# A four-layer transformer kernel: context transferred ahead of the first weights, layer 1 attention without zero blocks, a new order of steps

### Which function is being tuned?

```python
x = x + tanh(g_xattn[0]) * L0_xattn(layernorm(x), ctx, ...)    # 32 heads of 128, 4 kv heads; keys and values of [ctx, x]
x = x + tanh(g_ffn[0])   * L0_ffn(layernorm(x), ...)           # dynamic int8 quantisation, two quantised products
x = x + tanh(g_xattn[1]) * L1_xattn(layernorm(x), ctx, ctx, position_ids, src_mask, ...)
x = x + tanh(g_ffn[1])   * L1_ffn(...)                         # base product and weighted LoRA experts
x = x + tanh(g_xattn[2]) * L2_xattn(...)                       # 16 heads of 96, 4 kv heads
x = x + tanh(g_ffn[2])   * L2_ffn(...)                         # top-2 LoRA experts
x = x + tanh(g_xattn[3]) * L3_xattn(...)                       # autocorrelation by Fourier transforms
x = x + tanh(g_ffn[3])   * L3_ffn(...)                         # gate, up and down products

def L1_xattn(query, key, value, position_ids, src_mask, Wq, Wk, Wv, Wo):   # 32 heads of 128, 8 kv heads
    q, k, v = (t @ W, by heads)                                # keys and values of ctx alone: 64 keys a batch
    q = q * cos + rotate_half(q) * sin                         # k the same
    scores = where(src_mask == 0, -1e9, q @ k.T / sqrt(128))
    x = softmax(scores) @ v
    return x @ Wo
```

### Which lines change?

The input x and the identity come in one transfer, the context is sent ahead of the first weight tile, and the gates come later. The first value product waits for halves of its tile and takes the low parts of the weights last. In layer 1 the probabilities lie in 64-wide blocks with both batches side by side, so two transposes serve a group instead of four, and each batch's value product contracts over its own 64 rows into a PSUM bank of its own; the second of these banks is score bank 1, so all scores of layer 1 use bank 0. The zeroing of the blocks is gone. The lists of steps are anew.

```diff
+def score_bank(step):
+    return "s%d" % (step[2] % 2 if step[1] != 1 else 0)
...
-    if kind == "BLANK":
-        return dict(pool=["blank"])
...
-        return me("v", "dve", "lo")
+        return {o: ("dve", step, "lo") for o in (("v", "s1") if step[1] == 1 else ("v",))}
...
-START = """LN:a0 LO TURN:a0 WARM:q1:8:9 hi TURN:ctx HI LO lo SPREAD:ctx LO WARM:q1:5:103 lo hi LO WARM:q1:7:102 hi LO HI VALUES:0:0 hi
-    VALUES:0:1 LO HI"""
+START = """LO LO WARM:q1:12:103 LO LN:a0 TURN:a0 LO TURN:ctx SPREAD:ctx hi HI WARM:q1:14:9 hi VALUES:0:0 HI HI VALUES:0:1"""
...
-    HI LO hi HI lo GAIN0 lo HI WO:0:5 HI LO hi HI hi ROPE PV:0:7 hi lo lo hi WO:0:6 hi hi KROPE:0 WO:0:7 VALUES:1:0 hi lo OUT:0 lo
-    VALUES:1:1 hi hi hi"""
-FEED0 = """LN:f0 QUANT0 hi LO KROPE:1 KEYS:1:1 BLANK QTURN0:0 HI QTURN0:1 HI LO WARM:p:2:105 GATE0 HI WARM:p:20:104 QUANT0I QTURN0:2 LO
-    DOWN0 KTURN:0 hi"""
+    WO:0:4 LO HI LO LO WO:0:5 hi PV:0:6 PTURN:0:7 hi LO ROPE GAIN0 PV:0:7 WO:0:6 hi KROPE:0 lo lo WO:0:7 OUT:0 HI"""
+FEED0 = """LN:f0 KTURN:0 QUANT0 KEYS:1:1 LO HI LO VALUES:1:0 lo HI KROPE:1 QTURN0:0 QTURN0:1 GATE0 hi QUANT0I HI VALUES:1:1 QTURN0:2 LO hi
+    KTURN:1 lo DOWN0 WARM:p:14:104 LO"""
...
-INPUTS = [("x", D, F32, 0), ("ident", P, F32, 0), ("ctx", D, F32, 1), ("gates", 16, F32, 1), ("pos", P, I32, 8),
+INPUTS = [("x_ident", D + P, F32, 0), ("ctx", D, F32, 0), ("gates", 16, F32, 8), ("pos", P, I32, 8),
...
+                if lay == 0 and h == 0:
+                    bank_free(step, o)
+                    w = splitv[tile_at[tile] % SPLIT_SLOTS]
+                    by_halves(bank[o][:, 0:n], rows, [[w[:, a, k * n:(k + 1) * n] for a in range(2)] for k in range(KC)],
+                              **halves(tile), passes=((0, 0), (1, 0), (0, 1))).then_inc(pe_done, one(step, "made"))
+                    return
...
-                for t in range(G):
+                for t in range(G // 2 if lay == 1 else G):
                     mm = pe.transpose(bank["p"][:, t * P:(t + 1) * P], prob[g % 2][:, t * P:(t + 1) * P], ident[:, :])
...
+                if lay == 1:
+                    bank_free(step, "s1")
+                    for b in range(BC):
+                        own = slice(b * S, (b + 1) * S)
+                        mm = pe.matmul(values_out(1, hd)[:, b, :], V[own, kv * P:kv * P + hd], PT[own, 0:n], start=True, stop=True)
+                    mm.then_inc(pe_done, one(step, "made"))
+                    return
                 for b in range(BC):
-                    v0 = kv * P if lay == 1 else b * G * hd + kv * hd
+                    v0 = b * G * hd + kv * hd
                     mm = pe.matmul(bank["v"][0:hd, b * n:(b + 1) * n], V[:, v0:v0 + hd], PT[:, b * n:(b + 1) * n],
                                    start=True, stop=True)
...
-                copy(PT[:, :], bank["p"][:, :], step, "out")
+                n = G * S if lay == 1 else G * P
+                copy(PT[:, 0:n], bank["p"][:, 0:n], step, "out")
...
-            def blank(step):
-
-                pool.wait_ge(dve_done, at("dve", ("DOWN0",), "x"))
-                for i in range(2):
-                    ins = pool.memset(prob[i][:, :], 0.0)
-                ins.then_inc(pool_done, one(step, "blank"))
```

More of the change, by code:

```diff
@@ L212, in banks @@
     if kind == "SCORES":
[L213 removed]
+        return me(score_bank(step), "act", "exp")
     if kind == "PTURN":
@@ new lines @@
+LAYER0 = """QUERIES:0:0 hi HI QUERIES:0:1 lo lo lo QTURN:0:0 LO lo HI KEYS:0:0 QTURN:0:1 hi hi hi KEYS:0:1 QUERIES:0:2 HI hi lo lo lo hi lo
+    SCORES:0:0 SCORES:0:1 QTURN:0:2 GATES QUERIES:0:3 SCALE:0:0 QUERIES:0:4 lo lo QTURN:0:3 lo SCALE:0:1 PTURN:0:0 HI SCORES:0:2
+    QTURN:0:4 HOT SCALE:0:2 QUERIES:0:5 lo PV:0:0 HI LO PTURN:0:1 hi SCORES:0:3 hi hi lo QTURN:0:5 lo QUERIES:0:6 HI LO PV:0:1
+    PTURN:0:2 HI SCALE:0:3 SCORES:0:4 LO lo hi HI hi LO WO:0:0 QUERIES:0:7 lo SCALE:0:4 PV:0:2 QTURN:0:6 KEYS:1:0 lo HI HI lo
+    PTURN:0:3 SCORES:0:5 HI lo LO WO:0:1 PV:0:3 PTURN:0:4 HI SCALE:0:5 HI SCORES:0:6 hi QTURN:0:7 LO SCALE:0:6 MASK WO:0:2 PV:0:4
+    PTURN:0:5 lo LO lo hi lo lo hi WO:0:3 PV:0:5 HI SCORES:0:7 lo PTURN:0:6 LO LO hi lo LO lo LO HI LO hi HI SCALE:0:7 LO LO lo
+    WO:0:4 LO HI LO LO WO:0:5 hi PV:0:6 PTURN:0:7 hi LO ROPE GAIN0 PV:0:7 WO:0:6 hi KROPE:0 lo lo WO:0:7 OUT:0 HI"""
@@ new lines @@
+FEED0 = """LN:f0 KTURN:0 QUANT0 KEYS:1:1 LO HI LO VALUES:1:0 lo HI KROPE:1 QTURN0:0 QTURN0:1 GATE0 hi QUANT0I HI VALUES:1:1 QTURN0:2 LO hi
+    KTURN:1 lo DOWN0 WARM:p:14:104 LO"""
+LAYER1 = """LN:a1 hi HI TURN:a1 HI LO QROPE:0 LO QUERIES:1:0 QROPE:1 QUERIES:1:1 LO hi hi HI QTURN:1:0 HI hi QUERIES:1:2 HI SCORES:1:0 lo hi
+    QUERIES:1:3 QTURN:1:1 SCALE:1:0 HI QROPE:2 hi LO SCORES:1:1 hi LO PTURN:1:0 QUERIES:1:4 SCALE:1:1 QROPE:3 QTURN:1:2 PV:1:0 hi HI
+    SCORES:1:2 HI LO SCALE:1:2 QROPE:4 hi PTURN:1:1 WO:1:0 QTURN:1:3 PV:1:1 SCORES:1:3 LO QROPE:5 hi lo PTURN:1:2 QUERIES:1:5 hi
+    QTURN:1:4 QUERIES:1:6 HI SCALE:1:3 QROPE:6 LO HI PV:1:2 QTURN:1:5 SCORES:1:4 QUERIES:1:7 PTURN:1:3 LO SCALE:1:4 HI HI HI
+    QTURN:1:6 SCORES:1:5 LO QROPE:7 SCALE:1:5 WO:1:1 PV:1:3 PTURN:1:4 SCORES:1:6 WO:1:2 LO LO LO SCALE:1:6 GAIN2 QTURN:1:7 hi PV:1:4
+    PTURN:1:5 LO HI SCORES:1:7 LO LO hi SCALE:1:7 WO:1:3 PV:1:5 LO HI PTURN:1:6 HI HI HI HI LO HI HI WO:1:4 hi PV:1:6 PTURN:1:7 HI
+    LO HI LO HI LO hi lo WO:1:5 PV:1:7 LO HI LO WO:1:6 LO WO:1:7 OUT:1 FOLD1 WARM:v:3:107 lo hi LO"""
@@ new lines @@
+FEED1 = """LN:f1 TURN:f1 lo HI HI hi LORA1 HI lo LOGIT1 SCORE1 COEF1 lo BASE1 HTURN1 BASE1LO HI UP1 WARM:v:15:106 hi hi hi ADD1"""
+LAYER2 = """LN:a2 LO TURN:a2 hi lo hi QUERIES:2:0 LO LO VALUES:2:0 KEYS:2:0 HI HI hi LO KEYS:2:1 HI hi lo QTURN:2:0 HI lo VALUES:2:1 lo hi
+    hi lo lo QUERIES:2:1 hi SCORES:2:0 QTURN:2:1 lo SCALE:2:0 QUERIES:2:2 HI SCORES:2:1 lo LO QTURN:2:2 PTURN:2:0 hi QUERIES:2:3 LO
+    SCALE:2:1 PV:2:0 PTURN:2:1 HI QTURN:2:3 SCORES:2:2 LO SCALE:2:2 PV:2:1 LO HI SCORES:2:3 WO:2:0 PTURN:2:2 hi HI LO SCALE:2:3
+    WO:2:1 PV:2:2 PTURN:2:3 LO HI HI LO lo hi hi PV:2:3 LO HI LO LO WO:2:2 HI LO WO:2:3 OUT:2"""
@@ new lines @@
+FEED2 = """LN:f2 lo CONTEXT3:0 BIAS2 HI TURN:f2 lo CONTEXT3:1 ROUTE2 BASE2 BASE2LO lo lo HTURN2 ADD2 HI"""
+MIX = """LN:a3 CONTEXT3:2 CONTEXT3:3 FORWARD3:0 FORWARD3:1 INVERSE3:0 hi hi TOP3:0 CONTEXT3:4 SUMS3:0 hi REST3:0 NORM3:0 INVERSE3:1
+    PICK3:0 WTURN3:0 TOP3:1 SUMS3:1 REST3:1 NORM3:1 PICK3:1 MIX3:0 lo hi HI WTURN3:1 hi RESULT3:0 MIX3:1 lo hi RESULT3:1
+    WARM:v:3:109 SUM3"""
+FEED3 = """LN:f3 TURN:f3 LO GATE3:0 LO hi HI GATE3:1 HTURN3:0 LO LO HI GATE3:2 HI hi LO GATE3:3 HTURN3:1 LO hi HTURN3:2 LO GATE3:4 lo hi HI
+    LO HTURN3:3 GATE3:5 lo lo lo HI HI hi DOWN3:0 HTURN3:4 DOWN3:1 HTURN3:5 lo DOWN3:2 HI lo HI lo ADD3 HI HI"""
@@ L462, in build @@
         QT = [sb("QT%d" % i, BC * G * S, F32, inner) for i in range(2)]
-        prob = [sb("prob%d" % i, BC * (G // 2 * P + S), F32, inner) for i in range(2)]
+        prob = [sb("prob%d" % i, G * P, F32, inner) for i in range(2)]
         PT = sb("PT", G * P, F32, inner)
@@ L492, in build @@
         bank = {n: ctx.enter_context(nc.psum_tensor("bank_" + n, [P, BANK], F32))
-                for n in ("q0", "q1", "t", "s0", "s1", "p", "v", "o")}
+                for n in ("q0", "q1", "t", "s0", "p", "o")}
+        value_banks = ctx.enter_context(nc.psum_tensor("bank_vs", [P, 2 * BANK], F32))
+        bank["v"], bank["s1"] = value_banks[:, 0:BANK], value_banks[:, BANK:2 * BANK]
         zTv = hid[:, :].rearrange("p (a k c) -> p a k c", a=2, k=KC)[:, :, :, S:3 * S]
@@ L589, in halves, with by_halves @@
                 return dict(w_hi=[at("act", ("HI", i, h), "hi") for h in range(2)], w_lo=[at("dve", ("LO", i, h), "lo") for h in range(2)])
-            def by_halves(out, rows, columns, w_hi, w_lo, lhs_hi=None, lhs_lo=None):
+            def by_halves(out, rows, columns, w_hi, w_lo, lhs_hi=None, lhs_lo=None, passes=((0, 0), (0, 1), (1, 0))):
                 n = len(rows)
                 pe.wait_ge(act_done, w_hi[0])
-                for a, b in ((0, 0), (0, 1), (1, 0)):
+                for a, b in passes:
                     for k in range(n):
@@ L604, in by_halves @@
                                 pe.wait_ge(act_done, lhs_hi)
-                        mm = pe.matmul(out, rows[k][a], columns[k][b], start=a == b == k == 0, stop=a == 1 and k == n - 1)
+                        mm = pe.matmul(out, rows[k][a], columns[k][b], start=a == b == k == 0, stop=(a, b) == passes[-1] and k == n - 1)
                 return mm
@@ L705, in values @@
                 tokens(lay)
-                w, w_lo = tile_hi(tiles_of(step)[0][0])
+                tile = tiles_of(step)[0][0]
                 o, n = "s%d" % h, G * HD[lay]
+                rows = [[ctxTv[:, a, k, :] if lay == 1 else keys_of[:, a, k, h, :] for a in range(2)] for k in range(KC)]
+                if lay == 0 and h == 0:
[4 more added lines that the diff above has]
+                    return
+                w, w_lo = tile_hi(tile)
                 bank_free(step, o)
```

(19 more changed lines are left out.)

52 lines of the change are left out of this document (15 added, 37 removed).

### What does the profiler show before the change?

One profiled execution on the slowest core, in us unless ns is written; L12 is line 12 of the kernel. 1 busy time (PEld: TensorE's weight loads), 2 busy tenths in 40 slices (PEclk: granted clock), 3 DMA queues, 4 the chain that ended last, 5 costly groups with the idle time before them and its releaser, 6 DMA issues.

```text
span 315.4 us, 4535 instructions; the slowest of 8 cores (309.0 to 315.4 us)
## 1 busy us (share of the span) xinstructions
PE 294.9 (93%) x1586; PEld 250.6 (79%) x1586; DVE 244.5 (78%) x379; ACT 199.8 (63%) x382; POOL 59.8 (19%) x50
## 2 busy tenths in 40 slices
PE   1999999999999997999999999999998887899997
PEld 1889988888888895878888888788996665478886
DVE  2476699769599887898979789656466798798993
ACT  2576799678774494458878685334488952564650
POOL 0000013221442322048424210000014102110000
PEclk9998898898899889899999999989999999999999
DMA  5999999999938956579974949634853598303000
GB/s 172 303 323 343 338 346 331 356 317 315 295 138 238 328 181 213 171 220 261 314 256 138 275 150 285 201 104 163 259 168 134 170 264 285 133 2 100 0 3 33
DMA packets 11111, 68.04 MB, mean 216 GB/s; under 512 B 1360, under 2 KB 1744, under 8 KB 4048
## 3 DMA queue, kind: packets, MB, share of 16 engines
q1 hardware_dynamic: 11088, 67.74, 66.6%
HBM read 67.47 MB, written 0.26 MB: 215 GB/s over the span
## 4 chain that ended last, share of the span: by engine, by line
PE 85%; DVE 4%; ACT 4%; DMA 3%; POOL 2%; issue 1%; SPq 0%; POOLq 0%; ACTq 0%; DVEq 0%
PE bank_q L623 23%; PE bank_o L623 22%; PE bank_s L623 7%; PE bank_s L759 5%; PE bank_q L605 5%; PE bank_v L780 5%; DMA ctx_sb<-in_ctx 3%; PE bank_t L738 3%; PE bank_p L768 3%; PE bank_p L642 2%; PE bank_v L642 1%; POOL prob L1590 1%; ACT split L1015 1%; ACT prob L1086 1%; PE bank_q L642 1%
## 5 line engine op out<-in xcount | busy, mean ns | idle before, releaser
L1209 DVE TENSOR_TENSOR split<-raw,split 128x1024 fp32r<-128x1024 f32 (+4 forms) x94 | 147.2, 1584 | 8.3 <-ACT split L1015 8.2
L1015 ACT ACTIVATE split<-raw 128x1024 fp32r<-128x1024 f32 (+5 forms) x99 | 120.8, 1249 | 12.4 <-PE bank_o L623 6.7
L623 PE MATMUL bank_o<-split,OT 128*128 128x512 f32 (+1 forms) x240 | 61.9, 410 | 0.0
L623 PE MATMUL bank_q<-split,hid 128*128 128x512 f32 (+1 forms) x240 | 60.1, 400 | 0.0
L623 PEld LDWEIGHTS bank_o<-split,OT 128*128 128x128 f32 (+1 forms) x240 | 45.4, 194 | 9.6
L623 PEld LDWEIGHTS bank_q<-split,hid 128*128 128x128 f32 x240 | 45.1, 194 | 8.1
L1590 POOL TENSOR_TENSOR prob<-prob,sinv 128x512 f32<-128x512 f32 (+1 forms) x20 | 25.4, 1270 | 115.2 <-DVE sinv L1334 115.2
L1086 ACT ACTIVATE prob<-bank_s,bias 128x128 f32<-128x128 f32 (+1 forms) x80 | 26.5, 346 | 9.1 <-DVE bias L1325 9.0
L1574 POOL TENSOR_TENSOR qn<-rotary 128x512 f32<-128x512 f32 x9 | 18.0, 2000 | 34.6 <-DVE rotary L1288 34.6
L780 PE MATMUL bank_v<-PT,V 128*128 128x256 f32 (+1 forms) x80 | 21.6, 394 | 0.8 <-ACT PT L1015 0.8
L759 PE MATMUL bank_s<-KT,QT 128*128 128x128 f32 (+2 forms) x160 | 21.3, 278 | 0.0
(11 more groups left out here) (230 smaller groups left out, 391.8 us busy)
## 6 DMA issues: line engine op xcount, KB each, us to landing
raw<-in_weights SPq DMA_DIRECT2D x54, 1024.0 KB, 8.0
raw<-in_weights SPq DMA_DIRECT2D x7, 768.0 KB, 6.1
inv<-in_ffn SPq DMA_DIRECT2D x1, 1152.0 KB, 23.2
four<-in_fourier SPq DMA_DIRECT2D x1, 832.0 KB, 10.6
rope_sb<-in_rope SPq DMA_DIRECT2D x1, 512.0 KB, 19.5
raw<-in_weights SPq DMA_DIRECT2D x1, 512.0 KB, 7.0
raw<-in_weights SPq DMA_DIRECT2D x1, 384.0 KB, 8.6
route_sb<-in_route SPq DMA_DIRECT2D x1, 324.0 KB, 7.8
```

The lines of the kernel that those rows point to most:

```text
L623: mm = pe.matmul(out, lhs[i][a], rhs[i][b], start=first and i == a == b == 0, stop=last and i == len(lhs) - 1 and (a, b) == passes[2][:2])
L1015: act.activation(dst, src, ACT.Copy, **scaled).then_inc(act_done, one(step, event))
L1209: dve.tensor_tensor(w[:, 1, half(i, h)], raw[i % RAW_SLOTS][:, half(i, h)], f(w[:, 0, half(i, h)]), ALU.subtract).then_inc(dve_done, one(s ...
```

### How long did it take before?

| what | us |
|---|---|
| median of 3 runs (316.98 to 318.33) | 318.24 |
| the profiled execution's own time | 317.25 |
| its span on the slowest core (core 6) | 315.4 |
| spans of the 8 cores | 309.0 to 315.4 |
| TensorE busy | 294.9 (93%) |
| VectorE busy | 244.5 (78%) |
| ScalarE busy | 199.8 (63%) |
| 0 to 14.0 us, before the first values: TensorE busy | 6.93 |
| 14.0 to 53.0: TensorE busy; mean granted clock | 39.00; 0.91 |
| 53.0 to 101.8: TensorE busy; clock | 48.80; 0.90 |
| 101.8 to 124.3, feed-forward 0: TensorE busy; clock | 20.25; 0.87 |
| 124.3 to 190.0, most of layer 1: TensorE busy; clock | 64.51; 0.97 |

### What did the forecast say?

TensorE, busy 93% of the span, was taken to bound the kernel where the change acts. Start 1.5 + feed-forward 0 2.5 + layer 1 4.8 + order elsewhere 0.7 = 9.5 us, so 308.7; predicted 309 us, range 305 to 314.5.

### Did it help?

The kernel now needs 1.6% less time.

The kernel after takes 312.77 us (median of 10 runs, 311.18 to 313.83) against 318.07 us for the kernel before in the same series (10 runs). The ratio is 0.9838, 95% interval 0.9808 to 0.9868, so 1.6% faster. The profiled execution took 312.45 us; its cores' spans are 308.3 to 310.7 us.

The account below looks back on a forecast made before the run.

Parts of the forecast that it names:

- Layer 1, forecast 4.8 us: Layer 1: cheaper transposes and value products in eight groups, less about 1 us for moved key transposes and waits; together 4.8 us.
- The transposes of the probabilities: Layer 1: transposes fall from four records to two per group, 0.36 us between starts to 0.18; 1.4 us in eight groups.
- the two value products on different halves of the rows: Layer 1: each batch uses half the rows, in two banks; partial overlap saves 0.3 us a group, 2.4 us.
- The strongest counter-case: Layer 1: one score bank stalls 1.5 us in eight groups (12 us), no value overlap; about 323 us; slower overall given 0.05.
- The start, forecast 1.5 us earlier: Kernel start: with the context ahead and first values by halves, the first value matmuls begin about 1.5 us earlier than 14.07.
- the twelve warm-ups ahead of the first transposes: Kernel start: twelve warm-up matmuls before the first transposes take part of the gain back; no separate size given.
- the gain from starting the values by halves: Kernel start: first values by halves, with the context ahead, bring the first value matmuls about 1.5 us earlier; no separate size.
- Feed-forward 0, forecast 2.5 us shorter: Feed-forward 0: shorter fill, value matmuls replacing warm-ups, and 28 warm-ups overshooting; net 2.5 us saved.
- The first term: Feed-forward 0: a shorter fill, one value product instead of two, meets the chain to the quantised rows about 2 us earlier.
- The second, 1.2 us from value matmuls in place of 40 warm-ups: Feed-forward 0: second quantised rows ready at 119.0 us, warm-ups ran to 120.3; 3.1 us of value matmuls instead save 1.2 us.
- The third term: Feed-forward 0: the 28 warm-ups behind the down product overshoot by about 1 us.
- The rest, forecast 0.7 us: Elsewhere in the kernel: the new order of steps saves 0.7 us.

### Why the prediction came out high on the gain

The forecast was 309 us with a range of 305 to 314.5, and "faster" at 0.88; 312.77 us lies inside, and the direction is right. The size is not: 9.5 us were forecast, 5.3 measured (ratio 0.9838). That the time still lies in the range is partly luck: two of the four terms came out with the wrong sign, and gains in layer 2 and feed-forward 1, in part not the change's, gave 1.7 us more than forecast.

**The main cause of the gain** is cheaper attention groups in layer 1 together with an order that lets TensorE use them. On the cores that kept their TensorE clock layer 1 went from 69.9 to 66.8 us, 3.1 of the 4.7 us by which the spans shrank; another 1.5 is the order in layer 2. With the layer 1 blocks changed alone the span of the middle core fell by 2.3 us, with the order and start alone by 2.1, with both by 4.1; on cores without a spell at half clock the first two are 1.6 and 1.5.

**TensorE sets the pace, count its matmuls: right for layer 1.** It stayed busy 92% of the span, and what shortened a group on it (0.31 us, from 4.11 to 3.80) arrived in the time. At the start and in feed-forward 0 it was not so: there the chains on ScalarE and VectorE set when TensorE could go on.

**Layer 1, forecast 4.8 us, measured 3.1: right in its mechanism, one term twice too large.** The transposes of the probabilities gave 0.16 us a group, close to the forecast 0.18, so 1.3 us. The mis-sized term is the two value products on different halves of the rows, taken at 0.3 us a group (2.4 us): the product got 0.23 shorter (0.86 to 0.63), and 0.08 of that went to the output product ahead of it, so 0.15, or 1.2 us. Moved key transposes and waits gave about 0.6 us where 1 was forecast. The overlap was a guess then and is shown now: with both products put on the same rows the pair took 1.06 us instead of 0.63 and layer 1 3.1 us more. The strongest counter-case, stalls on the single score bank, cost 0.5 us once, and only in the old order. The median of the cores fell by 3.8 us (70.6 to 66.8); 0.7 of that belongs to the clock: on three cores of the kernel before the first query product ran at a granted clock of 0.50 (4.61 us instead of 3.07), and after the change it did not.

**The start, forecast 1.5 us earlier: wrong. The first value matmul came 0.3 us later, the first query product 0.7.** Two steps failed. The first is that the twelve warm-ups ahead of the first transposes take only "part of the gain back". They are 24 records of 0.21 us each at the start, not 0.11 as later, and kept TensorE until 9.1 us while the rows to transpose were ready at 6.4; so the context, already there, was transposed only 0.3 us earlier than in the kernel before. With 5 and 8 warm-ups instead of 12 and 14 the first query product started at 18.7 us instead of 20.4 to 20.9, and the spans were 1.9 us shorter. The second is the gain from starting the values by halves: ScalarE now rounds the first tile behind the spreading of the context and no longer ahead of it, so from the context's transposes to the first value matmul it took 3.8 us instead of 3.2, and from there to the first query product 6.1 instead of 5.7. This part was read from the traces; no run put the old order of these steps back alone.

**Feed-forward 0, forecast 2.5 us shorter: wrong, no shorter where the clock stayed up, 0.9 us longer as a median of the cores.** The forecast's own terms, 2 and 1.2 less 1, give 2.2. On cores that kept their clock the stretch took 21.5 us with the layer 1 blocks changed alone, in the old order, and 21.5 with the whole change. The first term, meeting the quantised rows earlier, held: from the end of layer 0's last output product to the first quantised transpose 9.1 us became 7.2, and TensorE now waits 1.2 us for the rows, so the fill in front of them is no longer the limit. The second, 1.2 us from value matmuls in place of 40 warm-ups, failed: from there to the second quantised transpose 8.8 us became 9.1. The step that was left out is that VectorE makes the rows which that transpose waits for. In both orders it first does two subtractions (3.5 us) and the rotation of the keys, and has read the second gate bank 5.7 us behind the start of the first quantised transpose; the rows are ready 8.8 us behind that start in the old order and 9.0 in the new, so no shorter filler on TensorE could help. The 1.2 us had also been read on a core at a granted clock of 0.81; at full clock the warm-ups outlasted the rows by 0.6 us in the kernel before. The third term, the 28 warm-ups, outlasted the normalised rows by 0.6 us where 1.0 was forecast, but these rows themselves came 1.0 us later, behind another subtraction on VectorE: 3.6 us became 5.2. The three come to nothing: -1.9, +0.3 and +1.6.

The growth of the median is the clock. The value product in place of the warm-ups needs a bank that VectorE still has to read, and TensorE idles 2.25 us for it. That idle time by itself costs nothing, as the rows come later still (TensorE waits 0.20 us for them behind the product). But on four of eight cores with the whole change the granted clock then fell to 0.50, the 12 matmuls took 4.3 to 4.6 us instead of 3.0, and the stretch 22.6 to 22.9 us; with the layer 1 blocks changed alone, where no idle time in this stretch was over 0.94 us, no core of eight showed this. On the chip of the main result two cores had it there (22.7 us) and three behind a wait of 2.32 us for the rotated keys (23.5 us). A kernel with the key transpose moved behind the value product ran on a chip on which that wait did not occur; it measured the same (ratio 0.9854 against 0.9853), so what the wait ahead of the key transpose costs stays open.

**The rest, forecast 0.7 us: too small, 2.4 measured.** 1.5 us of it are layer 2, whose work is unchanged: with the old order it took 44.1 us, with the new one 42.6, whatever stood in layer 1. TensorE's longer waits in it fell from 2.0 to 1.1 us on the slowest cores; the rest is not taken apart. The other 0.9 are in feed-forward 1, which in the old order and in the new takes either about 17.4 or about 18.6 us on a core, with all six kernels run at a high clock, so it is not put down to the change.

### What carries over to other kernels?

Before filler work is shortened in a latency chain, find what makes the operand at its end: here it was VectorE, whose queue held the same two subtractions and a rotation in front of the chain as before, so there was no saving. Then look at what the useful work needs: here a PSUM bank whose reader stood in that same queue, and behind the idle time the clock fell on half of the cores. Warm-up matmuls ahead of real work ran at a slow pace here (0.21 us a record); count them by their time there, and stop them before the first real operand is ready. When a transfer is moved ahead, move the steps that use it and leave the others where they stood. Two products with half the contraction pay if they lie on different row halves and in different banks, and cost more than the full one if they share their rows.

### What did the hardware show that was not expected?

The penalty of sharing rows: two fp32 products over 64 rows take 1.06 us in turn, over 128 rows 0.86, side by side 0.63.

The warm-up records at the very start stand 0.21 us apart (24 from 4.11 to 9.10 us) and later 0.11 (28 from 121.59 to 124.72 us), while the granted clock reads 1.00 in both stretches. At the start the pace of the records tells more than the clock column; why the two differ is open.

The normalisation on VectorE that feeds layer 1 took 0.94 us while GpSimd zeroed two buffers beside it and 0.49 us with no zeroing. Where the zeroing began 1 us ahead of it and only its end overlapped (the order and start alone), it took 0.49 too; why is open.

The half clock falls on some cores and not on others in one run of one program: with the whole change beside its parts it fell on cores 2, 4, 5 and 6 in feed-forward 0, not on 0, 1, 3 and 7. One such spell makes 12 matmuls 1.2 to 1.6 us longer and the stretch 1.1 to 1.5, as much as single terms of this prediction. Ahead of a wait it can cost nothing: on core 4 of the kernel after it fell on the gate products, the wait behind them shrank from 2.25 to 1.03 us, and feed-forward 0 took 21.5 us as without it.
